# First stage of a gated cross-attention kernel: x fetched by GpSimd through a list of row numbers

## What was changed

GpSimd first writes a table of row numbers, xi[p, b] = 128 b + p, with one iota. Then it fetches x itself: for each batch row one indirect transfer of 128 rows of 512 bytes, four for a group, all counted on the group's semaphore, which VectorE now waits for at 16 per transfer. The fetches of groups 0 and 1 are issued before the loop; those of group g + 2 come behind the two steps of group g in GpSimd's program. GpSimd's loop is written out over the 16 groups. The sync engine no longer loads x, and no longer waits for it.

```diff
@@ first stage
+            xi = sb(st, "x_rows", [P, B], I32)
+            x_rows = x.rearrange("b s d -> (b s) d")
...
                     def load(g, p, slot):
                         if later(g, 2):
-                            sp.wait_ge(x_loaded[slot], 16 * p)
                             sp.wait_ge(cT_done, g - 1)
                             sp.wait_ge(mask_ready, g - 1)
                         b0 = g * GB
-                        sp.dma_start(X[:, bass.ds(b0, GB), :], x[bass.ds(b0, GB), :, :].rearrange("b s d -> s b d"))\
-                          .then_inc(x_loaded[slot], 16)
                         sp.dma_start(ctxs[:, slot, :, :],
...
                 @block.gpsimd
                 def _(pool):
+                    pool.iota(xi[:, :], pattern=[[P, B]], base=0, channel_multiplier=1).then_inc(xi_ready, 1)
                     pool.memset(half_neg[:, :], -0.5).then_inc(const_filled, 1)
...
-                    def norm(g, p, slot):
-                        norm_pool(pool, g, slot, ln, lnA)
-
-                    def group(g, slot, nxt, nxt2, prv, p):
-                        if nxt2 is not None:
-                            norm(nxt2, p + 1, slot)
-
-                    over_groups(pool, norm, lambda g, slot: None, group, lambda g, slot: None)
+                    def fetch(g):
+                        for b in range(g * GB, (g + 1) * GB):
+                            pool.indirect_dma_start(
+                                out=X[:, b, :], out_offset=None, in_=x_rows,
+                                in_offset=bass.IndirectOffsetOnAxis(ap=xi[:, b:b + 1], axis=0))\
+                                .then_inc(x_loaded[g % 2], 16)
+
+                    pool.wait_ge(xi_ready, 1)
+                    for g in range(2):
+                        fetch(g)
+                    for g in range(NG):
+                        norm_pool(pool, g, g % 2, ln, lnA)
+                        if g + 2 < NG:
+                            fetch(g + 2)
...
                     def moments(g, p, slot):
-                        v.wait_ge(x_loaded[slot], 16 * (p + 1))
+                        v.wait_ge(x_loaded[slot], 16 * GB * (p + 1))
                         norm_moments(v, g, slot, lambda b: x_of(g, b), ln, lnA)
```

More of the change, by code:

```diff
@@ L262, in flamingo_gated @@
             w_loaded = sem("a_w_loaded")
+            xi_ready = sem("a_x_rows_ready")
             wT_done = sem("a_wT_done")
```

## What the kernel has to compute

```python
def _L0_xattn_ref(x1, x2, x2_mask, W, diagonal):
    x1_rep = jax.nn.relu(jnp.einsum('bld,hd->blh', x1, W))
    x2_rep = jax.nn.relu(jnp.einsum('bld,hd->blh', x2, W))
    scores = jnp.einsum('bih,bjh->bij', x1_rep * diagonal, x2_rep)
    m = (1.0 - x2_mask.astype(scores.dtype)) * NEG
    alpha = jax.nn.softmax(scores + m[:, None, :], axis=-1)
    return jnp.einsum('bij,bjd->bid', alpha, x2)
...
x = x + jnp.tanh(g_xattn[0]) * _L0_xattn_ref(_layernorm(x, axis=-1), ctx_1024, mask_BxS2_if1, ...)
x = x + jnp.tanh(g_ffn[0]) * _L0_ffn_ref(_layernorm(x, axis=-1), ...)      # 8 experts, top 2
x = x + jnp.tanh(g_xattn[1]) * _L1_xattn_ref(_layernorm(x, axis=-1), ctx_1024, ...)
x = x + jnp.tanh(g_ffn[1]) * _L1_ffn_ref(_layernorm(x, axis=-1), ...)
```

## The kernel as it stood

| | |
|---|---|
| time, median of 3 runs (lowest to highest) | 1573.32 us (1572.49 to 1581.24) |
| profiled execution, span from first to last instruction | 1576.8 us |
| busy: PE / VectorE (DVE) / ScalarE (ACT) / GpSimd (POOL) | 86% / 79% / 45% / 49% of the span |
| first stage, from the first instruction to the first work of the second stage | 0 to about 113.5 us |
| transfers of x | 16, of 256 KB each, median 3.1 us from issue to landing |

### One profiled run, no edit

The page is one execution under the profiler, slowest core; times in us unless marked ns, Lnnn a source line. Parts: engine busy times, 40 slices in busy tenths (PEclk is TensorE's granted clock), DMA queues, the critical chain, the costliest instruction groups (busy, mean ns, idle before and its releaser), DMA issues. The chain is left out here.

```text
span 1576.8 us, 25925 instructions
## 1 busy us (share of the span) xinstructions
PE 1355.6 (86%) x6811; PEld 979.6 (62%) x6834; DVE 1253.2 (79%) x3362; ACT 712.7 (45%) x1413; POOL 768.3 (49%) x706
## 2 busy tenths in 40 slices
PE   5867999999999999999968888888888885599997
PEld 4655666666666666666646766676666664466665
DVE  5976777777777777777567999999999977699996
ACT  4654443444444444444424334333443341477775
POOL 1214555555555555555344555555555553354454
PEclk9988998999999999999959999999999998799999
DMA  3451000000000000000001101010011000000000
GB/s 106 131 151 45 1 1 1 0 0 0 0 0 0 0 0 0 0 0 1 1 16 22 21 9 22 11 17 16 12 20 17 8 9 1 0 21 20 20 20 27
DMA packets 96768, 29.48 MB, mean 19 GB/s; under 512 B 55940, under 2 KB 96300, under 8 KB 96708
## 3 DMA queue, kind: packets, MB, share of 16 engines
q1 hardware_dynamic: 96708, 28.77, 8.0%
HBM read 19.51 MB, written 4.19 MB: 15 GB/s over the span
## 5 line engine op out<-in xcount | busy, mean ns | idle before, releaser
L722 POOL TENSOR_TENSOR b_hl<-b_hf,b_hh 128x512 fp32r<-128x512 f32 (+1 forms) x176 | 225.6, 1288 | 257.1 <-ACT b_hh L915 257.1
L930 ACT ACTIVATE b_sg<-b_psG 128x512 f32<-128x512 f32 (+1 forms) x224 | 133.4, 596 | 270.9 <-PE b_psG L839 266.9
L1132 DVE TENSOR_TENSOR b_mu<-b_psU,b_sg 128x512 f32<-128x512 f32 x176 | 120.2, 689 | 145.1 <-PE b_psU L839 143.2
L915 ACT ACTIVATE b_hh<-b_hf 128x512 fp32r<-128x512 f32 (+1 forms) x224 | 139.1, 621 | 1.9 <-DVE b_hf L1119 1.9
L2310 POOL TENSOR_TENSOR d_hq<-d_hc,d_big 128x512 bf16<-128x512 f32 x64 | 82.3, 1285 | 107.3 <-DVE d_hc L2393 106.4
L1119 DVE TENSOR_TENSOR b_hf<-b_psW,b_mu 128x512 f32<-128x512 f32 x176 | 119.7, 680 | 0.0
L1781 POOL TENSOR_TENSOR c_pn<-c_pr,c_iv 128x616 f32<-128x616 f32 x64 | 81.7, 1276 | 72.4 <-DVE c_iv L1940 51.8
L216 DVE TENSOR_SCALAR c_n<-c_y,c_ln_mean,c_ln_rstd 128x128 f32<-128x128 f32 x192 | 107.4, 639 | 10.9 <-POOL c_ln_rstd L229 10.5
L964 POOL TENSOR_TENSOR b_ex<-ebase,b_dif 128x8 f32<-128x8 f32 x64 | 106.9, 1697 | 11.5 <-DVE b_dif L1027 10.5
L809 PE MATMUL b_psY<-b_hl,dh 128*128 128x512 f32 (+1 forms) x224 | 108.8, 486 | 1.1 <-DVE b_hl L722 0.7
L1682 ACT ACTIVATE c_pT<-c_psP 128x512 f32<-128x512 f32 x64 | 38.1, 595 | 141.7 <-PE c_psP L1486 141.7
(11 more groups left out here) (307 smaller groups left out, 3642.9 us busy)
## 6 DMA issues: line engine op xcount, KB each, us to landing
X<-in_x SPq DMA_DIRECT2D x16, 256.0 KB, 3.1
out_x<-X SPq DMA_DIRECT2D x16, 256.0 KB, 2.3
ctxs<-in_ctx SPq DMA_DIRECT2D x16, 154.0 KB
mski<-in_mask_BxS_if SPq DMA_DIRECT2D x16, 154.0 KB, 4.1
ctxv<-in_ctx SPq DMA_DIRECT2D x16, 154.0 KB
c_ctxs<-in_ctx SPq DMA_DIRECT2D x16, 154.0 KB
c_kbd<-c_kT SPq DMA_DIRECT2D x128, 19.2 KB, 1.9
c_vp<-c_vs SPq DMA_DIRECT2D x64, 19.2 KB
```

Source lines behind the costliest of these rows:

```text
L722: eng.tensor_tensor(hl[0:m, q, :], hf[0:m, q, :], hh[0:m, q, :].bitcast(F32), ALU.subtract).then_inc(ready, 1)
L915: act.activation(hh[0:m, q, :], hf[0:m, q, :], ACT.Copy).then_inc(hh_ready, 1)
L930: act.activation(sg[0:m, j % 2, :], psG[j % 2][0:m, :], ACT.Silu).then_inc(sg_ready, 1)
L1132: v.tensor_tensor((hf if j < ST else mu)[0:m, q, :], psU[j % 2][0:m, :], sg[0:m, j % 2, :], ALU.mult).then_inc(mu_ready, 1)
```

## A guess before measuring

The prediction took VectorE to set the first stage's pace, with GpSimd's four transfers per group overfilling its idle time: 1573 + 14 (groups) + 3.5 (start) + 1 (row-number list) = 1592 us, between 1575 and 1626 us.

## Measured

Run time went up by 1.2%.

The changed kernel takes 1592.23 us (median of 4 runs, 1588.55 to 1602.20); the kernel before, with one more run beside it, takes 1573.84 us (4 runs, 1572.49 to 1581.24). The ratio is 1.012, with a 95% interval of 1.0091 to 1.0149: slower. The profiled execution took 1591.01 us, with a span of 1589.2 us.

A forecast was written before the change was run, and what follows sets the result against it.

The forecast's parts named there:

- VectorE sets the pace: First stage: VectorE, busy 18.7 of 20 us, was taken to set the pace, a group of four batch rows every 5.66 us.
- GpSimd has 4.38 us to spare per group: First stage: GpSimd idles 4.38 us of each group, with no slack behind, as VectorE's next step already waits 0.20 us.
- threshold of 1.09 us a transfer: Groups of the first stage: 4.38 / 4 = 1.09 us is the most a transfer may cost GpSimd before each group grows.
- A transfer costs GpSimd 1.35 us: Each indirect transfer of 128 rows: estimated 1.35 us of GpSimd, a third above its small power step of 1.01 us.
- The groups: First stage: each group grows by 4 x 1.35 - 4.38 = 1.0 us, over 14 groups 14 us.
- Building 128 descriptors is what costs: Reason for the transfer's price on GpSimd: building 128 descriptors should cost more than the power step's 1.01 us.
- The start costs 3.5 us: Start: eight transfers ahead of GpSimd's first variance step put it at 12.7 us in place of 9.18 us, 3.5 us more.
- the table of row numbers 1 us: Start: writing the list of row numbers was put at a microsecond.
- The sum, 1592 us: Whole kernel: 1573 + 14 (groups) + 3.5 (start) + 1 (list of row numbers) = 1592 us.
- slower by more than 1%: Whole kernel: the outcome given chance 0.65, against 0.33 for within 1% and 0.02 for faster by over 1%.
- The strongest way to the other side: Groups: a transfer costs GpSimd under 1.09 us and fits its idle time, only the start grows, about 1575 us; no own chance.

## Looking back

### Why the prediction was right

**The cause, in one sentence.** GpSimd works in order, and four transfers of 1.25 us each with its two small steps (the first is called the variance step below) fill it for 6.3 us per group, where VectorE needs 5.6 us: the small steps that VectorE waits for come late, and the second stage's first statistics on VectorE start 13.1 us later (127.8 against 114.7 us). With only three of the four batch rows fetched this way a group took 5.61 us again; with the same rows in eight transfers of 64 a group took 11.04 us and the kernel 1669.8 us; with one plain transfer per group, still on GpSimd, the kernel took 1575.59 us against 1575.38 us.

**VectorE sets the pace, and GpSimd has 4.38 us to spare per group.** This held. It makes a threshold of 1.09 us a transfer, and the step over it is what the runs show: at three transfers (3.8 us) no growth in the groups, at four (5.0 us) growth, at eight (9.7 us) 5.4 us a group.

**A transfer costs GpSimd 1.35 us.** It was a guess, a third above GpSimd's dearest small step. Measured: 0.95 us and 0.30 us of issue ahead of it, 1.25 us. With that the prediction's sum gives 4 x 1.25 - 4.38 = 0.62 us a group; measured were 0.70 us and not 1.0 us, and over the stage 8.2 us and not 14 us. Part of this is the count: 12 groups grew and not 14, since the fetches behind the first two groups' steps delay the start instead. The groups are the term that was most off.

**Building 128 descriptors is what costs.** That reason was wrong, though the size came out near: 64 rows cost 1.21 us and 128 rows 1.25 us. Nearly all of the price is paid once per transfer. The Trainium skill, page "DMA: Bandwidth & Descriptors", section "Anatomy of one DMA — SWDGE (gpsimd) path", says of the latency of a whole transfer: "You can emit a lot of descriptors before the incremental cost shows up". For the time that GpSimd is held the runs agree: 64 rows more cost 0.04 us.

**The start costs 3.5 us, and the table of row numbers 1 us.** The first variance step came 3.2 us late, near the 3.5 us that eight transfers ahead of it had given. But the second group's step then stands behind four more transfers, and the third group's is 5.7 us late, so the start was put too low; the prediction had counted these transfers among the groups. The table costs next to nothing: with the table and the written-out loop alone the kernel took 1575.04 us against 1576.40 us.

**The sum, 1592 us, against 1592.23 us.** The agreement to a quarter of a microsecond is partly luck. In the first pair of traces the first stage grows by 13.1 us where the sum had 18.5 us: 5.7 us for the start, 8.2 us for the groups and 0.9 us less behind them, against 4.5 and 14 us. The first comparison of medians gave 18.4 us; a second one, of the same two kernels, gave a ratio of 1.0091 (1.0062 to 1.0120), which is 14.3 us of 1575.38 us. What follows the first stage took 1461.4 and 1455.6 us in two traces of the change, and 1457.3 to 1462.1 us in four of kernels whose groups GpSimd didn't hold up. So the rest of the 18.4 us is taken to be scatter between executions: those of the kernel before alone lie between 1572.49 and 1581.24 us, and of the four of the change the longest, 1602.20 us, had the lowest granted clock of TensorE, 0.926 (0.934 to 0.936 in the others). That reading fits the runs but wasn't tested by itself. Whether the kernel is slower by more than 1%, to which the prediction gave 0.65, isn't settled: the two ratios, 1.012 and 1.0091, lie on either side, and both intervals hold 1.01. That it is slower is clear of the noise in both.

**The strongest way to the other side, a transfer under 1.09 us.** It was a near thing: by the same sum, 0.16 us less a transfer would have let the groups keep their pace, with the start alone left. With three of the four batch rows, where the work fits, the kernel was 1.0025 (1.0001 to 1.0049) times that of before.

**VectorE hardly slows GpSimd's transfers here.** A transfer takes 0.95 us at the start, where VectorE has not begun, and 0.95 us in the groups, where VectorE is busy for 16.71 of 20 us. Only the first of each four, which starts beside the VectorE step that applies the reciprocal deviations (xn), takes 1.02 us in the steady groups, with 0.19 in place of 0.30 us of issue ahead of it. The Trainium skill, page "SBUF — State Buffer", section "SBUF: two separate sides", warns that some VectorE operations lock GpSimd out while it writes descriptors. Whether VectorE ran in such a mode no run here shows. VectorE does lose a little: with one plain transfer per group, issued 0.14 us ahead of xn, this step took 1.25 us in place of 1.12 us and a group 5.75 us.

**The stretch behind the groups.** From the last variance step to the second stage's first statistics it took 18.2 and 20.2 us in two executions of the same changed kernel, and 19.1 us before. The prediction had no term for it. TensorE's granted clock over the stretch was 0.88, 0.75 and 0.81, and the same pair of matmuls took 1.02 us at 2.4 GHz and 1.91 us at 1.2 GHz. What made the clock fall in one execution and not in the other is left open.

### What to carry to other kernels

An engine with idle time can take work for free only up to the idle time per round of the engine that sets the pace: compare the two per group, and add the small steps of its own that others wait for, since they queue behind the new work. Count transfers, not rows: through a list on GpSimd 64 rows cost 1.21 us and 128 rows 1.25 us, and a plain transfer of 512 rows 0.80 us, so fewer and larger transfers are the lever. A transfer of more than 128 rows through the list was not tried. At the start of a stage, count what stands ahead of the first small step in program order: here eight transfers, 3.2 us.

### What was not expected

One plain transfer of 512 rows costs GpSimd 0.80 us, less than a transfer of 64 rows through the list (0.91 us and 0.30 us of issue). And GpSimd was the engine that bound the stage while the profile showed it busy for 16.32 of 20 us and VectorE for 16.71 us: the 0.19 to 0.30 us ahead of each transfer, 1.1 us in a group of 6.32 us, is not counted as busy but is not free either.
